# x laid out transposed for the first products, rows 0 and 1 of A turned in sweep 0, and two columns' early products placed at its end

**Trace summary.** One profiled execution on the slowest core, in us unless ns is written; L12 is line 12 of the kernel. 1 busy time (PEld: TensorE's weight loads), 2 busy tenths in 40 slices (PEclk: granted clock), 3 DMA queues, 4 the chain that ended last, 5 costly groups with the idle time before them and its releaser, 6 DMA issues.

```text
span 1362.9 us, 14532 instructions
## 1 busy us (share of the span) xinstructions
PE 1325.4 (97%) x6128; PEld 518.2 (38%) x6128; DVE 500.1 (37%) x736; ACT 440.5 (32%) x341; POOL 50.6 (4%) x55
## 2 busy tenths in 40 slices
PE   7999999999999989999999999999999999999997
PEld 6333334333333323444334443333333344433333
DVE  4999877753233222110011100322112533223434
ACT  2110212111433575655466554455662000000000
POOL 0000000010000000000000000000000000000101
PEclk7999999999999999999999999999999899999999
DMA  9999999999999856878578877588869587869993
GB/s 382 422 421 420 421 421 421 421 421 421 421 421 388 296 182 226 298 263 284 193 283 294 286 253 257 199 282 280 295 223 352 179 277 267 283 220 400 419 421 122
DMA packets 65408, 433.97 MB, mean 318 GB/s; under 512 B 12224, under 2 KB 12608, under 8 KB 12736
## 3 DMA queue, kind: packets, MB, share of 16 engines
q1 hardware_dynamic: 60064, 431.73, 83.1%
q10 hardware_dynamic: 5280, 1.31, 0.4%
HBM read 431.71 MB, written 1.31 MB: 318 GB/s over the span
## 4 chain that ended last, share of the span: by engine, by line
PE 89%; DMA 6%; DVE 3%; issue 1%; POOL 1%; SPq 0%; POOLq 0%; DVEq 0%
PE acc L489 41%; PE acc_next L478 25%; PE acc_next L489 16%; DMA slot<-in_A_transposed 4%; DMA slot<-in_A_natural 2%; PE transposed L463 2%; PE nat L514 1%; PE nat L517 1%; POOL row_rstd L412 1%; PE nat L432 0%; PE nat L524 0%; PE transposed L499 0%; PE acc_next L424 0%; PE acc L432 0%; DMA par_sb<-in_par 0%
## 5 line engine op out<-in xcount | busy, mean ns | idle before, releaser
L489 PE MATMUL acc<-slot,features 128*64 128x512 f32 x2784 | 641.5, 600 | 12.9 <-DVE features L553 7.0
L396 ACT ACTIVATE slot<-slot 128x2048 f32<-128x2048 f32 x210 | 395.9, 1906 | 384.8 <-DMA slot<-in_A_transposed 169.2
L478 PE MATMUL acc_next<-slot,features 128*128 128x512 f32 x792 | 345.1, 594 | 0.0
L489 PEld LDWEIGHTS acc<-slot,features 128*64 128x64 f32 x2784 | 192.8, 138 | 389.2 <-issue 360.4
L489 PE MATMUL acc_next<-slot,features 128*64 128x512 f32 x1112 | 260.5, 593 | 0.0
L478 PEld LDWEIGHTS acc_next<-slot,features 128*128 128x128 f32 x792 | 148.8, 190 | 187.2 <-issue 182.6
L626 DVE TENSOR_REDUCE rowsums_then_x3T<-slot 128x4 f32<-128x2048 f32 x85 | 190.1, 2281 | 15.7 <-DMA slot<-in_A_natural 14.9
L637 DVE TENSOR_TENSOR acc_sb<-acc,partial 128x512 f32<-128x512 f32 x47 | 32.5, 692 | 439.1 <-issue 201.2
L489 PEld LDWEIGHTS acc_next<-slot,features 128*64 128x64 f32 x1112 | 78.3, 137 | 154.5 <-issue 152.2
L384 ACT ACTIVATE partial<-transposed 128x512 f32<-128x512 f32 x60 | 35.2, 593 | 205.3 <-PE transposed L463 205.3
L639 DVE COPY acc_sb<-acc 128x512 f32<-128x512 f32 x23 | 15.9, 692 | 228.8 <-PE acc L489 186.0
(11 more groups left out here) (62 smaller groups left out, 296.1 us busy)
## 6 DMA issues: line engine op xcount, KB each, us to landing
slot<-in_A_transposed SPq DMA_DIRECT2D x325, 1024.0 KB, 6.8
slot<-in_A_natural SPq DMA_DIRECT2D x85, 1024.0 KB, 26.5
out<-features ACTq DMA_DIRECT2D x10, 128.0 KB, 13.8
slot<-in_x SPq DMA_DIRECT2D x1, 1024.0 KB, 4.8
slot<-in_x SPq DMA_DIRECT2D x1, 256.0 KB, 5.2
weights_sb<-in_weights SPq DMA_DIRECT2D x2, 112.0 KB, 4.8
vectors_sb<-in_vecs SPq DMA_DIRECT2D x1, 160.0 KB, 4.3
eye_sb<-in_eye SPq DMA_DIRECT2D x1, 64.0 KB, 4.9
```

The source lines that it names most:

```text
L396: nc.scalar.activation(slot_sb[bufs[dst]["slot"]][:], source[:], ACT.Square).then_inc(squares_done, 1)
L478: last = nc.tensor.matmul(bank[:], feats[:, st["J"] * TC + q, low:low + 2, :].rearrange("p b d -> p (b d)"), a[:, q, :], start=NEXT in fir ...
L489: last = nc.tensor.matmul(bank[half, :], x_op[:, st["J"] * TC + q, :], a[:, q, :], start=part in first and q < 2, stop=ends_here and q >= 2)
```

**Timings so far.**

| what | value |
|---|---|
| time, median of 3 runs | 1366.13 us (1364.59 to 1366.29) |
| the profiled execution's own time | 1364.98 us |
| its span | 1362.9 us |
| TensorE matmul busy | 1325.4 us (97%) |
| VectorE, ScalarE busy | 500.1 us, 440.5 us |
| read from memory | 431.71 MB |
| share of the chain that ended last: TensorE, DMA, VectorE | 89%, 6%, 3% |
| blocks loaded untransposed, transposed | 85, 325 |

**Task.**

```python
u = par_u[0]*par_u[1]*(diag_u[:,None]*x[:2048] @ W_u) + x[:2048]      # i likewise, rows 2048 and up, W_i
h = adj @ (adj.T @ concat(u, i))                                      # sweeps 0 and 1
x = layernorm(x + layernorm(h)*gamma + beta + x)
y = x                                                                 # sweeps 2, 3, 4
for W, b in ((W0, b0), (W1, b1), (W2, b2)):
    y = ((adj*adj) @ y) @ W.T + b
x = layernorm(x + y)
Ax = adj @ x                                                          # sweep 5
x = layernorm(x + 1 - 0.1*x - 0.01*sum(x*Ax, axis=1))
neigh = (adj @ x) / (sum(adj, axis=1) + 1)                            # sweep 6
x = layernorm(x + concat(x, neigh) @ W.T)
```

**Modification.**

- The host also sends x transposed, the first 2560 rows on partitions 0 to 63 and the rest on 64 to 127. The transposes of x and the copies go; the first products read either half of the partitions, in six groups of tiles, and VectorE makes e group by group. Sweep 0 waits for the groups that a block needs, and column 0 takes its blocks in the order of `E_ORDER`. The copy of x comes after e. Four small inputs are issued by ScalarE.
- `EARLY` takes row 1 from column 1 on (before: from column 5 on), so 19 blocks are turned and not 15; 81 are loaded untransposed, and row 1 has two products left in sweep 1.
- The early products of columns 7 and 8 are placed behind the end of column 9. Sweep 1 takes its blocks ahead in rising order.
- Row 0's projection in sweep 1 (chunk 10) is placed behind the end of row 1's products; the NEXT product of row 1 comes up to 8 blocks later.
- VectorE sums a column's last block behind its finish.

The plan, in the order of the file:

```diff
+SHORT_CHUNK = NC
+SHORT_LAG = 8
-EARLY = {0: range(0, NC), 1: range(5, NC)}
+EARLY = {0: range(0, NC), 1: range(1, NC)}
...
+HALF = NT // 2
+E_GROUPS = [range(0, 8), range(HALF, HALF + 8), range(8, 16), range(HALF + 8, HALF + 16), range(16, HALF), range(HALF + 16, NT)]
+E_ORDER = [1, 5, 6, 2, 3, 7, 8, 4, 9]
...
+def e_groups_of(j):
+    return max(g for g, tiles in enumerate(E_GROUPS) for t in range(j * TC, (j + 1) * TC) if t in tiles) + 1
...
+HELD_COLUMNS = 2
...
-            js = [j for j in [i] + ahead[::-1] + done if not done_early(i, j)]
+            js = [j for j in [i] + ahead + done if not done_early(i, j)]
...
-        natural = [j for j in range(NC) if j not in rows]
+        natural = [j for j in (E_ORDER if i == 0 else range(NC)) if j not in rows]
...
-            if at >= 3 and waiting and i < NC - 1:
+            if at >= 3 and waiting and i < NC - HELD_COLUMNS:
                 add(0, **waiting.pop(0))
...
-                        later.append((at + LAG[s], dict(k=k, i=i, j=j, part=NEXT, source="slot", buf=own, squared=next_w)))
+                        later.append((at + (SHORT_LAG if s * NC + k == SHORT_CHUNK + 1 else LAG[s]), dict(k=k, i=i, j=j, part=NEXT, source="slot", buf=own, squared=next_w)))
...
-        if k + 1 < len(steps) and needs(steps[k + 1]) != n:
+        if n == SHORT_CHUNK:
+            k = ends[n + 1, THIS][1]
+        elif k + 1 < len(steps) and needs(steps[k + 1]) != n:
             k += 1
         project_after.setdefault(k, []).append(n)
```

Loads, first products and waits:

```diff
+    by_row_sums = sorted((k + 1.5 if k in this_end else k, k) for k, st in enumerate(steps)
+                         if st["sweep"] == 0 and st["source"] == "slot" and st["part"] == THIS)
+    rowsum_number = {k: q for q, (_, k) in enumerate(by_row_sums)}
...
-        xT_sb = partial[0:D, :, :].rearrange("p c n -> p (c n)")
+        xT_sb = partial[:, 0:HALF * P // C, :].rearrange("p c n -> p (c n)")
...
-        dense_banks = [acc[0][:], acc[1][:], nat[0][:].rearrange("p a t d -> p (a t d)"),
-                       nat[1][:].rearrange("p a t d -> p (a t d)"), acc_next[0][:]]
+        nat_banks = [b[:].rearrange("p a t d -> p (a t d)") for b in nat]
+        dense_banks = [acc[0][:], acc[1][:], nat_banks[0], nat_banks[1], acc_next[0][:], acc_next[1][:]]
...
+            sp.dma_start(w_sb[0:D], weights).then_inc(weights_loaded, 16)
+            sp.dma_start(w_sb[D:P], weights).then_inc(weights_loaded, 16)
+            for h in range(2):
+                sp.dma_start(xT_sb[:, h * HALF * D:(h + 1) * HALF * D], xT[:, h * HALF * D:(h + 1) * HALF * D]).then_inc(xT_loaded[h], 16)
             for part, rows in x_parts:
                 sp.dma_start(part, x[:, rows, :]).then_inc(x_loaded, 16)
-            sp.dma_start(eye_sb[:], eye).then_inc(inputs_loaded, 16)
-            sp.dma_start(w_sb[0:D], weights).then_inc(inputs_loaded, 16)
-            sp.dma_start(w_sb[D:P], weights).then_inc(inputs_loaded, 16)
-            sp.dma_start(v_sb[:], vecs).then_inc(inputs_loaded, 16)
-            sp.dma_start(dg_sb[:], diag).then_inc(inputs_loaded, 16)
-            sp.dma_start(par_sb[:], par).then_inc(inputs_loaded, 16)
...
-                    sp.wait_ge(e_ready, NT // 8)
+                    sp.wait_ge(x_copied, 2)
...
-            for g in range(NT // 8):
-                for h in range(2):
-                    act.wait_ge(x_transposed, 2 * g + h + 1)
-                    nc.scalar.copy(xT_sb[:, (2 * g + h) * C:(2 * g + h + 1) * C], xT_banks[(2 * g + h) % 4][0:D, :]).then_inc(xT_copied, 1)
+            act.dma_start(dg_sb[:], diag).then_inc(inputs_loaded, 16)
+            act.dma_start(par_sb[:], par).then_inc(inputs_loaded, 16)
+            act.dma_start(eye_sb[:], eye).then_inc(inputs_loaded, 16)
+            act.dma_start(v_sb[:], vecs).then_inc(inputs_loaded, 16)
...
+            pe.wait_ge(weights_loaded, 32)
+            for q in range(HALF):
+                if q in (0, HALF // 2):
+                    pe.wait_ge(xT_loaded[0 if q == 0 else 1], 16)
+                for h in range(2):
+                    t = h * HALF + q
+                    g = 2 * (q // 8) + h
+                    w = W_USER if t < USERS // P else W_ITEM
+                    part = slice(h * D, h * D + D)
+                    last = nc.tensor.matmul(dense_banks[g][:, q % 8 * D:q % 8 * D + D], xT_sb[part, q * P:(q + 1) * P],
+                                            w_sb[part, w, :], start=True, stop=True)
+                    if t == E_GROUPS[g][-1]:
+                        last.then_inc(dense_done, 1)
             pe.wait_ge(inputs_loaded, 16 * N_INPUTS)
-            pe.wait_ge(x_loaded, 32)
...
-            for c in range(NC):
-                if c >= 4:
-                    pe.wait_ge(xT_copied, c - 3)
-                for q in range(TC):
-                    last = nc.tensor.transpose(xT_banks[c % 4][0:D, q * P:(q + 1) * P], x_tiles(c * TC + q, c * TC + q + 1)[:, 0, :], eye_sb[:])
-                last.then_inc(x_transposed, 1)
-            for g in range(NT // 8):
-                pe.wait_ge(xT_copied, 2 * g + 2)
-                for q in range(8):
-                    t = 8 * g + q
-                    w = W_USER if t < USERS // P else W_ITEM
-                    last = nc.tensor.matmul(dense_banks[g][:, q * D:(q + 1) * D], xT_sb[:, t * P:(t + 1) * P],
-                                            w_sb[0:D, w, :], start=True, stop=True)
-                last.then_inc(dense_done, 1)
-            pe.wait_ge(e_ready, NT // 8)
+            e_known = 0
             known = 0
             for k, st in enumerate(steps):
                 s, n, part = st["sweep"], st["n"], st["part"]
@@ -443,6 +463,9 @@
                 if needs(st) + 1 > known:
                     known = needs(st) + 1
                     pe.wait_ge(x_ready, known)
+                if s == 0 and part == THIS and e_groups_of(st["J"]) > e_known:
+                    e_known = e_groups_of(st["J"])
+                    pe.wait_ge(e_ready, e_known)
```

VectorE and the host:

```diff
-            dve.wait_ge(x_loaded, 32)
-            for part, rows in x_parts:
-                link(V.tensor_copy(feat[X_BUF][:, rows, :], part))
...
-            for g in range(NT // 8):
-                rows = slice(8 * g, 8 * g + 8)
-                bank = dense_banks[g].rearrange("p (t d) -> p t d", d=D)
+            dve.wait_ge(x_loaded, 32)
+            for g, tiles in enumerate(E_GROUPS):
+                rows = slice(tiles[0], tiles[-1] + 1)
+                bank = dense_banks[g].rearrange("p (t d) -> p t d", d=D)[:, 0:len(tiles), :]
                 dve.wait_ge(dense_done, g + 1)
-                link(V.tensor_tensor(bank, bank, dg_sb[:, rows].unsqueeze(2).to_broadcast([P, 8, D]), ALU.mult))
-                V.tensor_tensor(feat[OPERAND[0]][:, rows, :], bank, x_tiles(rows.start, rows.stop), ALU.add).then_inc(e_ready, 1)
-            dve.wait_ge(e_ready, NT // 8)
+                link(V.tensor_tensor(bank, bank, dg_sb[:, rows].unsqueeze(2).to_broadcast([P, len(tiles), D]), ALU.mult))
+                cuts = [rows.start] + [c for c in (BLOCK // D,) if rows.start < c < rows.stop] + [rows.stop]
+                for a, b in zip(cuts, cuts[1:]):
+                    last = V.tensor_tensor(feat[OPERAND[0]][:, a:b, :], bank[:, a - rows.start:b - rows.start, :], x_tiles(a, b), ALU.add)
+                    if b < rows.stop:
+                        link(last)
+                last.then_inc(e_ready, 1)
+            for part, rows in x_parts:
+                V.tensor_copy(feat[X_BUF][:, rows, :], part).then_inc(x_copied, 1)
+            dve.wait_ge(x_copied, 2)
+            dve.wait_ge(e_ready, len(E_GROUPS))
             for k, st in enumerate(steps):
-                if k in rowsum_number:
-                    b = bufs[st["buf"]]
-                    dve.wait_ge(slot_loaded[b["slot"]], 16 * b["loads"])
-                    V.tensor_reduce(rowsum[:, st["I"], st["J"] * TC:(st["J"] + 1) * TC], slot_sb[b["slot"]][:], AX.X, ALU.add).then_inc(rowsums_done, 1)
+                if k in rowsum_number and this_end.get(k) != n:
+                    sum_rows(st)
...
                 for m in project_after.get(k, []):
                     finish(m)
+                if k - 1 in rowsum_number and this_end.get(k - 1) == steps[k - 1]["n"]:
+                    sum_rows(steps[k - 1])
...
-        "x": tiled(a["x"]), "weights": weights, "vecs": vecs,
+        "x": tiled(a["x"]),
+        "xT": np.ascontiguousarray(np.concatenate([a["x"][:N // 2].T, a["x"][N // 2:].T], axis=0)),
```

More of the change, by code:

```diff
@@ L179, in plan, with layers_kernel @@
     return steps, bufs, turns, ends
-def layers_kernel(nc, out, Anat, At, x, weights, vecs, diag, par, eye):
+def layers_kernel(nc, out, Anat, At, x, xT, weights, vecs, diag, par, eye):
     f32 = mybir.dt.float32
@@ L233, in layers_kernel @@
     both_chunk = {st["n"] for st in steps if st["part"] == BOTH}
-    rowsum_number = {k: q for q, k in enumerate(k for k, st in enumerate(steps) if st["sweep"] == 0 and st["source"] == "slot" and st["part"] == THIS)}
```

(19 more changed lines are left out.)

**Outcome.** Change in run time: -0.35%.

| | before | changed |
|---|---|---|
| time, median (range) | 1366.59 us (1364.59 to 1367.14) | 1361.63 us (1359.61 to 1362.12) |
| the profiled execution's own time | 1364.98 us | 1362.12 us |
| its span | 1362.9 us | 1360.1 us |
| TensorE busy | 1325.4 us | 1325.1 us |
| read from memory | 431.71 MB | 428.82 MB |

The ratio is 0.9965, with a 95% interval of 0.9953 to 0.9977: 3.1 to 6.4 us faster. The two profiled executions lie 2.8 us apart and the medians 5.0 us, since the one of before is among the fastest of its kernel and the one of after the slowest.

What follows compares the result with a forecast made beforehand. Loads and TensorE were taken to bound sweeps 0 and 1 nearly level. Loads gain 6.9 us (10.0 less 3.1), TensorE 8 us; taking 1 us off leaves a 6 us gain: 1360.0 us, range 1357.0 to 1363.8.

Steps and rivals of the forecast that it cites:

- The two limits run nearly level: Sweeps 0 and 1: loads land a block every 2.49 us; TensorE takes 1.72 us a product, about 1.02 us per turned half.
- what is gained before TensorE's last wait for a load is gained at the end: Sweep 1: after the wait ending at 344.14 us, products run back to back to 500.8 us, so the gain carries through.
- The loads: Sweeps 0 and 1: four blocks fewer save 10.0 us, xT adds 3.1 us; the awaited load lands 6.9 us earlier.
- The new limit: Sweep 1: the load awaited until 344.14 us lands near 337.2 us, 6.9 us earlier, with TensorE 8 us earlier, just ahead.
- TensorE is 8 us earlier: Sweeps 0 and 1: first product about 12 us earlier, waits of about 4 us lost, four more turned blocks cost 8.2 us.
- A gain of 6 us: Whole kernel: the load's 6.9 us less 1 us for column 0 waits and lag, giving 1360.0 us; faster 0.78.
- The rival: Sweep 1, rows 0 and 1: VectorE's two finishes of about 9.3 us delay row 2's copy, TensorE waits 6 us; 1366 us, same 0.17.

**Why the prediction was right about the time, and where it was not.**

The cause of the measured outcome: sweeps 0 and 1 are bounded by two chains, the stream of 1 MB blocks and TensorE, which lay within some microseconds of each other, and the change moves both. With its start alone (x also loaded transposed, first products without transposes) the kernel took 1370.35 us against 1366.71 us before: TensorE began 13.9 us earlier and gave 12.6 us of it back in waits for loads. With its plan alone (row 1 of A turned in sweep 0, loads and closings reordered) it took 1370.79 us: no wait for a load was left, but TensorE had more to do. Each half is 3 to 4 us slower alone (ratio 1.0022 for both), and together they are 5.0 us faster, 1361.63 us against 1366.59 us (ratio 0.9965, 0.9953 to 0.9977). The new order of the blocks, in column 0 and in sweep 1, and VectorE's later sum of a column's last block were not tried alone.

Point by point:

- *The two limits run nearly level, and what is gained before TensorE's last wait for a load is gained at the end.* This held. The last projection of sweep 1 came at 496.96 us and not 500.76, 3.80 us earlier; with the start alone it came 3.55 us later, with the plan alone 4.53 us later.
- *The loads: 10.0 us less for four blocks, 3.1 us more for xT.* The second term was measured: with xT loaded a second time, TensorE's last wait for a load and the end of sweep 1 both came 3.1 us later, and in the kernel with the start alone the wait that had ended at 344.14 us ended at 347.68 us, 3.54 us later. The saving of four loads has no measurement of its own, as in no kernel with them did TensorE wait for a load in sweep 1.
- *The new limit is still the load of sweep 1 for which TensorE waited until 344.14 us, now 6.9 us earlier at 337.2 us, with TensorE just ahead of it.* This is the step that failed. In the changed kernel TensorE waits for no load in sweep 1. It waits in columns 0 to 2 of sweep 0, the last time over 0.3 us until 70.40 us, and from there to the end of sweep 1 it is TensorE that sets the time.
- *TensorE is 8 us earlier: 12 us from a first product that starts earlier and 4 us from waits that go away, less 8.2 us for four more turned blocks.* The start gave more, 13.80 us (first product at 15.69 us, was 29.49). The waits did not go away: 4.3 us before and 4.6 us after, only moved to columns 0 to 2, where the early start meets blocks that have not landed. The turned blocks cost more than their transposes, as the products behind a transpose take 1.87 us and not 1.72. The length of a column tells how much. With one turned block, from the chain of the kernel before (start us, us, what held the end):

```profile
95.76 0.59 PE nat L517 x4
...
117.42 0.59 PE nat L517 x4
```

  That is 21.66 us. With two it is 25.73 us, of which 1.72 us is a product that sweep 1 no longer does, so a turned block costs 25.73 - 21.66 - 1.72 = 2.35 us and four cost 9.4 us, not 8.2. Then 13.80 - 0.3 - 9.4 = 4.1 us, less 0.26 us for a slower first product (3.68 us and not 3.42), is 3.84 us, and 3.80 us was measured. The prediction took off 1 us for waits in column 0; 2.5 us came there and 2.1 us in columns 1 and 2.
- *A gain of 6 us.* That it came so near is partly luck. By the traces sweep 1 ended 3.8 us earlier, so the forecast was 2 us too high there: 1.8 us more from the start stood against 1.2 us more for the turned blocks and 4.3 us of waits that stayed. The median difference, 5.0 us, is larger than 3.8 us; its interval, 3.1 to 6.4 us, holds both. The change does not explain the rest: the plan of sweeps 2 to 6 is the same in both kernels. From the last projection of sweep 1 to the end, the profiled execution of the kernel before took 862.1 us and that of the changed kernel 863.1 us; in the first 9 us of that stretch the granted clock was 1.00 and 0.90. The executions of the changed kernel spread by 2.5 us, and 31 executions of the kernel before, taken beside the experiments, by 5.0 us, so the rest stays open.
- *The rival: VectorE's two finishes of rows 0 and 1 of sweep 1, back to back, hold the copy of row 2's sum, and TensorE waits 6 us.* It did not come about. The two finishes did run back to back, but TensorE had row 2's products meanwhile. The timeline of the changed kernel, all engines:

```profile
279.33 0.69 DVE L669 TENSOR_TENSOR acc_sb<-acc,partial 128x512 f32<-128x512 f32 x1 [1.18 <-PE acc L512]
...
280.06 0.69 DVE L597 TENSOR_REDUCE work<-nat 128x256 f32<-128x512 f32 x1
...
281.62 0.66 PE L540 MATMUL nat<-eye_sb,acc_sb 128*128 128x128 f32 x4
...
298.64 0.69 DVE L689 COPY partial<-acc_next 128x512 f32<-128x512 f32 x1
299.64 0.69 DVE L671 COPY acc_sb<-acc 128x512 f32<-128x512 f32 x1 [0.31 <-PE acc L512]
...
301.24 0.66 PE L540 MATMUL nat<-eye_sb,acc_sb 128*128 128x128 f32 x4
```

  The finishes take 18.6 us, 280.06 to 298.64 us, and the projections of rows 1 and 2 lie 19.6 us apart, 281.62 to 301.24 us. VectorE was ready for row 2's sum with 0.31 us to spare.

  The danger sat at row 1's sum instead, and one piece of the change keeps it away: row 0's projection is placed behind row 1's products, so VectorE copies row 1's sum, at 279.33 us, before it begins the two finishes. Without that piece the copy came only behind row 0's finish, TensorE waited 6.60 us, and the kernel took 1371.48 us in a single execution; without it and without the held products 1370.67 us (ratio 1.0026 to the kernel before, 0.61% over the changed kernel). So a wait of the size named was real, in another place. Holding the early products of two columns brought nothing that shows: with that alone left out, TensorE waited no more and the kernel took 1360.36 us in a single execution.

**What to carry to other kernels.**

Where two chains lie level, judge a change on each chain apart, and then take the later one at each point: a part that only shortens one chain, or costs the other a little, is worth nothing or less until its partner is in. An earlier start of an engine that is fed by loads is first given back as waits for the first blocks; count when the blocks of the first columns arrive, not only the one that was waited for last. And price extra work by how much longer its whole stretch gets (2.35 us a block here), not by its instructions alone (2.04 us). When two short chunks follow each other and an in-order engine does both the copy and a long finish, put the second chunk's copy ahead of the first chunk's finish.

**What the runs showed of the hardware.**

First products on two row halves. The instructions of the first products' line, before and then after (duration in ns, min/median/max, then first and last start in us):

```profile
L432 PE MATMUL acc<-weights_sb,partial x32: 272/272/320, 14.5 to 18.1; 64*128 64x64 f32 x32
...
L432 PE MATMUL acc_next<-weights_sb,partial x16: 418/418/418, 24.3 to 27.5; 64*128 64x64 f32 x16
```

```profile
L450 PE MATMUL acc<-weights_sb,partial x32: 417/417/473, 7.0 to 10.2; 64*128 64x64 f32 x32
...
L450 PE MATMUL acc_next<-weights_sb,partial x16: 417/417/417, 13.8 to 15.3; 64*128 64x64 f32 x16
```

And the windows of the same stretches, before and then after (start:end, length, busy us of TensorE, its weight loads, VectorE, ScalarE and GpSimd, granted clock, DMA share, GB/s):

```profile
14.50:18.00 3.50, 3.50 (x33) 3.46 (x32) 1.32 (x2) 0.96 (x2) 0.00 (x0) 1.00 0.99 419
...
24.00:28.00 4.00, 3.97 (x19) 3.78 (x18) 1.39 (x2) 0.00 (x0) 0.00 (x0) 0.50 1.00 418
```

```profile
7.00:10.00 3.00, 3.00 (x29) 3.00 (x30) 0.63 (x3) 0.00 (x0) 0.00 (x0) 1.00 1.05 437
```

Before, a matmul took 272 ns where the granted clock was 1.00 and 418 ns where it was 0.50. In the changed kernel the median is 417 ns, though the window shows a granted clock of 1.00: the duration is that of the lower level, 1.2 GHz. Other rows of the first 20 us side with the durations. In the kernel before, 8 records of the transposes of x took 1.92 us at 8.21 us and, at the same reading of 1.00, 1.04 us later on:

```profile
13.57 1.04 PE L424 MATMUL acc_next<-eye_sb,slot 128*64 128x128 f32 x8
```

The changed kernel's first block product took 3.68 us, as 8 records did at a granted clock of 0.50 behind a wait of 6.60 us. So the reading of the first microseconds is in doubt, and no run settles it. The starts are nearer to each other all the same: 32 records from 7.0 to 10.2 us are 103 ns apart, where 16 of the same duration before, from 24.3 to 27.5 us, were 213 ns apart. By that, two matmuls on different halves of the partitions overlap, if the clock was at the same level in both stretches; no run separates this from the rest of the start. The Trainium skill, TensorE: Matmul & The Clock Gate, Part 3: Packing small matmuls, says that matmuls whose operands lie in different row groups run at the same time, and these rows agree under that condition.

The long wait also slowed what followed it. In the kernel without the late projection and the held products, the granted clock was 1.00 before the wait of 6.60 us, 0.50 from 288.4 to 290 us behind it and 1.00 again from 294 us. 8 records took 3.68 us there and not 1.94, and the 9.3 us by which sweep 1 ended later are 6.6 us of wait and about 2.7 us more.

From 100 to 250 us the loads ran at 421 GB/s in all eight kernels, with TensorE busy for 144.3 us of the 150 in the one with the start alone and for all 150 in the changed kernel. The Trainium skill, DMA: Bandwidth & Descriptors, "Where 436 GB/s comes from", gives 435 GB/s as the ceiling of the fabric; the measured rate is 3% under it.
